# Weighted sums of an attention kernel taken per chunk of queries instead of per pair of chunks

### What is the reference?

```python
qkv = einsum('oc,bchw->bohw', w_qkv, x)          # 4 heads, d = 16, n = 3136 tokens
attn = softmax(einsum('bhdn,bhdm->bhnm', q, k) * d ** -0.5, axis=-1)
out = einsum('bhnm,bhdm->bhdn', attn, v)
return einsum('oc,bchw->bohw', w_proj, out) + x
```

### What does the change do?

A weigh step now takes one unit: the halves of the keys times the halves of the chunk's columns give the four 64x32 tiles, with 196 columns each. A bank holds the two chunks of a leg side by side, 196 columns each. There are 800 weigh steps per image instead of 400, each waiting for one exponential; ScalarE waits for a free ring buffer at every unit. The stores to DRAM write the same bytes, with rows of 196 floats. In the scheduler a step's result on TensorE counts as answered no earlier than those of all steps before it, and the two order strings that contain weigh steps are new.

```diff
-    "score": (("PE", 165),), "exp": (("ACT", 378),), "weigh": (("PE", 656),),
+    "score": (("PE", 165),), "exp": (("ACT", 378),), "weigh": (("PE", 330),),
...
-            needs[at("exp", u)].append((at("weigh", duo - EXP_RING // 2), None))
-        if u % 2 == 1:
-            needs[at("weigh", duo)] = [(at("exp", u), None)]
-            if tile == 0 and leg:
-                needs[at("weigh", duo)].append((at("copy", leg - 1), None))
+            needs[at("exp", u)].append((at("weigh", u - EXP_RING), None))
+        needs[at("weigh", u)] = [(at("exp", u), None)]
+        if tile == 0 and u % 2 == 0 and leg:
+            needs[at("weigh", u)].append((at("copy", leg - 1), None))
...
 IMAGE_ORDER = (
-    "MMsssMssMWssWsMssMWssWMsMWsssWMssMssWWMsWsMsssMMsWMWsMsWsMssWsWMsMsWsMsssMsWMssWMsWWsMsssMWsMWsssMWWsMssWsWMssMM"
...
+    "MsssMsMsWssWMssMWsWWMsWWMsWWMWsWsMWsssMWsMssMsWWMWssWsWMWsWsMWsWsWWMsWssMsWWMsWWMWWssWsMWMsMWsWsWMWWssWMWssWMWss"
...
 LAST_ORDER = (
-    "MsssMsMsWsWMsssMsWsMWssMssWsMsWsMWssMWssWsMssWMWssMsWsMsssWMssMWWssWMssWMssMsWssWWMssWMssWMssMWsssWMssWMssMsMsWs"
...
+    "MsssMsWMsWsWsWMWsMWssWsMsWsMWWsWWMsssWMWWssWMssMssMssWWMsWWMsWsMWWsWMWWsWsMsWWsWMsWWssMWsWMsWWssMsWWsMssWMsWsWMW"
...
-    lanes = [0, 0]
+    lanes, answered = [0, 0], 0
...
             for lane in [LANE[kind]] if kind in LANE else range(2):
                 lanes[lane] = ended
+            ended = answered = max(ended, answered)
...
-                for j in range(2):
-                    c = leg % 2 * 2 + j
-                    for s in range(2):
-                        p0 = CH * s + 32 * j
-                        sp.dma_start(scratch_parts[s, half, h, :, c * GTOK:(c + 1) * GTOK],
-                                     o_st[p0:p0 + D1 + 1, leg % 2, :]).then_inc(s_out_stored, 16)
+                for s in range(2):
+                    for t in range(2):
+                        p0 = CH * s + 32 * t
+                        dst = scratch_parts[s, half, h, :, leg % 2 * PAIR:(leg % 2 + 1) * PAIR]\
+                            .rearrange("d (j t n) -> d j t n", j=2, t=2)
+                        src = o_st[p0:p0 + D1 + 1, leg % 2, :].rearrange("d (j n) -> d j n", j=2)
+                        sp.dma_start(dst[:, :, t, :], src).then_inc(s_out_stored, 16)
...
-                if u >= EXP_RING and u % 2 == 0:
-                    act.wait_ge(s_pv_done, b * DUOS + u // 2 - EXP_RING // 2 + 1)
+                if u >= EXP_RING:
+                    act.wait_ge(s_pv_done, b * UNITS + u - EXP_RING + 1)
+                elif b:
+                    act.wait_ge(s_pv_done, b * UNITS + u - EXP_RING + 1)
...
-            def weigh(duo, b):
-                leg, kt = divmod(duo, TILES)
-                if kt == 0:
+            def weigh(u, b):
+                leg, kt = divmod(u // 2, TILES)
+                j = u % 2
+                if kt == 0 and j == 0:
                     pe.wait_ge(s_out_copied, b * LEGS + leg + 1)
                     if leg % 4 == 0:
                         pe.wait_ge(s_v_copied, b * 4 + leg // 4 + 1)
-                pe.wait_ge(s_exps, b * UNITS + 2 * duo + 2)
+                pe.wait_ge(s_exps, b * UNITS + u + 1)
                 for s in range(2):
-                    for j in range(2):
-                        p0 = CH * s + 32 * j
-                        last = mm(PS[p0:p0 + 32, PV_BANK, 0:GTOK], v_all[side(s), leg // 4, kt, :],
-                                  exps(2 * duo + j)[side(s), :], start=(kt == 0), stop=(kt == TILES - 1))
+                    for t in range(2):
+                        p0, n = CH * s + 32 * t, GTOK // 2
+                        last = mm(PS[p0:p0 + 32, PV_BANK, j * n:(j + 1) * n], v_all[side(s), leg // 4, kt, :],
+                                  exps(u)[side(s), t * n:(t + 1) * n],
+                                  start=(kt == 0 and j == 0), stop=(kt == TILES - 1 and j == 1))
                 last.then_inc(s_pv_done, 1)
```

More of the change, by code:

```diff
@@ L154, in layer0_needs @@
     for h in range(3):
-        left = [at("weigh", (4 * h + 4) * TILES - 1)] if attended else []
+        left = [at("weigh", (4 * h + 4) * TILES * 2 - 1)] if attended else []
         step(at("stack", h), *all_of("gqk", SIDE), *all_of("piece_s", SIDE), *left)
@@ L186, in attention_needs @@
         if u >= EXP_RING:
-            needs[at("exp", u)].append((at("weigh", duo - EXP_RING // 2), None))
-        if u % 2 == 1:
-            needs[at("weigh", duo)] = [(at("exp", u), None)]
-            if tile == 0 and leg:
-                needs[at("weigh", duo)].append((at("copy", leg - 1), None))
+            needs[at("exp", u)].append((at("weigh", u - EXP_RING), None))
+        needs[at("weigh", u)] = [(at("exp", u), None)]
+        if tile == 0 and u % 2 == 0 and leg:
+            needs[at("weigh", u)].append((at("copy", leg - 1), None))
     for leg in range(LEGS):
-        needs[at("copy", leg)] = [(at("weigh", leg * TILES + TILES - 1), None)]
+        needs[at("copy", leg)] = [(at("weigh", 2 * (leg + 1) * TILES - 1), None)]
         needs[at("store", leg)] = [(at("copy", leg), None)]
@@ L237 @@
-    "WsMsWsWMWMWH")
-LAST_ORDER = (
-    "MsssMsMsWsWMsssMsWsMWssMssWsMsWsMWssMWssWsMssWMWssMsWsMsssWMssMWWssWMssWMssMsWssWWMssWMssWMssMWsssWMssWMssMsMsWs"
[L240 to L252, removed]
@@ new lines @@
+    "MsssMsMsWssWMssMWsWWMsWWMsWWMWsWsMWsssMWsMssMsWWMWssWsWMWsWsMWsWsWWMsWssMsWWsMWWsMWWssWsMWMsMWsWsWMWWssWMWssWMss"
+    "MWssWMsWWsMsWssMWWsMsWsWssMWWssMWsqsMWWWWssMsWWssMWsWsqqsWWsMWsssWWsWMqWssMWWWsWMssWWMssWWMsWsMsMWssWWsMWWssHsWs"
+    "WMuMsWWMWMMWWWssWMWWFssWWvssppWsMWsWssWMMWsMsWsWsWMsMWsMsssMWWssMWsWsWMWsWsMsWsWsWMWWWMsWWMssWkskssWWWssFpMsWssW"
+    "tWMsWsMsWWsMWWsWMsWWsstkkWsWsWoWsssWpWsMWsWsstMssWMWWsMWstkkWsWssWWosWWMsvWsstWWsWssMtWjkkWssWWssosMWWsWMWWsWsMs"
+    "WWtsWMMssWWMWtksksWWsoWMssvtssWMMWsWsjsstkksWWoHMsWWssWWMWsWMWsWWssMtWMsWWMWssMWWsWsMWssMWssWWMsMsWsWsWMsWsMWsWs"
@@ new lines @@
+    "MWsWMsWsMWsstksskWWMsWsWWssWsWMWWWMsWsMWsWWssoWsMsWMsWMssMWssstWsMWWsWsWMkWtsWsWsMMWWsMWsWMWsssMsWWsMWssWMWWssMs"
+    "WsMWMWssksWvsWWsWMWWsWMsWWsMWssMWssWosWMstWMssMWWsjtsMWWMWWsMWssosWssHMWjsWsWsWMWsWsMWWWsWssMWMWssWWsMsWsMWssWMW"
+    "WsWsMWsWMsWWMWssgsWsWMsMWMsssWWMsWWsMssMsWsMsWWsMssWsMWWsWWsMsWMssWMWsWssMWWssMWMWWMsWsWsWMWsWsgWsMMWsWssWMWssWW"
+    "MWssWMWsWsWssMMWWWsssWMsWWsMWsWMWWssWsWMsWMWsMWsWWsWMsssWMsWsWMWsssMgsWsWMssgsWWsMsMWssWsWWMWWssMWsWMsssWMsWWWss"
+    "WWMWssWWMssWMsWWssHsWMWsWMWWMWMsWssaWMssMsWaaWMWsssMsaWMssWWWsWMsbbaWsWsMWsaWMsWWsMasWMWWsMssaWMWsWMsbbsWsWWsMsM"
@@ new lines @@
+    "WsWWMsWsMWWssWMssMsWsWMsWssMWsWWMsWWssMWWWsMssWWMsWsMWsWsWWMssWMsMWWWsssMWWsMWsMWWgsWMsssMsWWMsWsWMsWWssMWsWWMWW"
+    "sssgWMssMWWsWWsMWssWWsWssMWssMWWWMssWWMsWsWWsMsWsHsWsMWWMsssWMWMWWMssWWWsMWssMWWsMssWszzWssWsMsWWsWMWssyyMszzWss"
+    "WsWWWMssMsWsWsWMssWMsMWssWWMWssMWWWsMWsMsWsWsWMMWsssWWMWWsMsWWsWMWssWMWsWWsMsMWssMsWsWWsMWsWMWssWsMWssMWssWWMsWs"
+    "MssWWMWWMssWsMWsWsWMWWsMssWsWMWsWMWWWsMWssWMWssWMsWWssMWsWsMWsWsWMWssssWWMsWsWWMssMsWsHssMyWsMsWsWMWMWWssWsWMWsM"
+    "WsWsMWsWsWMsWsMsWWsMWWsMssMWMWsWsWMWMsssWWMsWsWMWssWWMssWsMssWMsWWsMWWWMWssWsMWWsWsMsWsWMWWssMsWsWMWssWMsWsWsWMs"
@@ new lines @@
+    "WMssWsMWWWMssWWWMssWsMssMWWsWsWMsWWMssMsWWsMWsssMWWWsWsMWWsMWsMssWsWWMWsssWsMWssWMWsWsWWMsMssWWsWMsWsWMWsWsHWsWs"
+    "MsWsMWsWWsMsMssWWMsWsWWMsWWsWMWsWssMWsMWWssWsMWMWsMsWssMWssWMWsWWsMsWWsMWsWWsMWssMWsWWMsssWWMsMssMsWsWsMMWsWsWsW"
+    "MWsWsMWsWWMssWWsWMsWWsMWsWsMsWssMWssMMsWWsWMssWMWsWsMssWMWsWMWssWsWWMMWMWsWWsMsWsMssMWsWWsWMsWWMssWWssWWsMsMsWWs"
+    "WsMsWsMsWWMWsWsWsMWsWWsMWMsWsMsssWMWWMWsWsWsMWsMWWsMWssWsWMWWsMWsssMWWWWMWWH")
+LAST_ORDER = (
+    "MsssMsWMsWsWsWMWsMWssWsMsWsMWWsWWMsssWMWWssWMssMssMssWWsMWsWMssWsWMWsWWsMsWWsWMsWWssMWsWMsWWssMsWWsMssWMsWsWsWMW"
+    "MssWWsMssWMWWsWMsWsWWMsMWsWssMWsWsMWWssWsWWsMsWWsHsWsWMsWsMWssWsWMWWMssWsMWsWWsMsWsWWMWsWMWssWWMssWsMWsWWsMssWWM"
+    "ssWWMWssWsMWWsWMWsssMssMWssMsWWMsWsWFssWsWMWWMWsWssWWMWssMWsMWsWWWssMWWMWssWsMWsWWsMWssMWWssMsWsMWsssMWWsWsMssWW"
+    "MssWMWWssMsWWsWMsWsWWMsWssMWWWssWMWsWMssWsMsWsWMssMsWWMsWMWssWWsWMWsWsMWWssWMWMsWssWFWsWMWssHWsWMsMsWssMWWssWWMs"
+    "WsMssWWMWsssWMsMWsWWMWsWsWMsssMWsWWsMWWWMsWWsMsWsWWsMsWWsMWssMWsWMWssWWsMsWWMssMWsWssMsWWMWsssWWMWsWsMWsWsMWssWW"
+    "MsWsMssMWWWsWMssWWMWsWsWMssWMsWWssMsWsWMsWWsWMsWssMWsWsWMsWWsMWsWMsWWssMWsMsWsMsWWsWMWssWMWsWsMsWWssMWssWsWWMWWs"
+    "sMWWsWHsWsMsWWsMWMsWsMsWsWWMWssWsWMWsMWssWWWMsssMWWsWsMssMWssWMWssWWsMWsMWssWWWMsWsWMssMWsWsMsWWMsWWWMWsssWMsWWs"
+    "MsWWsWMssWWsMWsWsMsWsWMsWsWsMsWWsMWsWsMsWsWsMWssMsWWWsMWsWsMsWMsWsWWsMWsWsMWsWsMWssMWssWsWMsWsWMsWWsMssMsWWMsWWM"
+    "sWWsWMsWWssMsWsWMssWMWssWWMssMWsWsMWsWWsWWsWMWsWHssMWsWsWMssWWMWssWWsMWsWMWssWsWMWsWWsMsWWsMssWMWssMWsssWMWWsMss"
+    "MWMsssWWMWsWWMssWWMsWsWsMWsWWsMWsWsWMsWWsWMssWMsWsWWsMWssMsWsMWsWWsMssWWMsWssMWWsWMWsWssWMsMsWsWsMWWWMWssWsMWsMW"
+    "ssWWMWssWWMsMssWWMsWssMWWssMsWsMWsWsWMWsWWMssWWWsMsWWMsWWssWMssWsWsMWWssWHsWsWMsWsMsWMsWWsWsWMsWsMWsWWWMsssWWMWs"
```

(13 more changed lines are left out.)

### What does the profiler show before the change?

One profiled execution on the slowest core, in us unless ns is written; L12 is line 12 of the kernel. 1 busy time (PEld: TensorE's weight loads), 2 busy tenths in 40 slices (PEclk: granted clock), 3 DMA queues, 4 the chain that ended last, 5 costly groups with the idle time before them and its releaser, 6 DMA issues.

```text
span 9177.6 us, 381164 instructions
## 1 busy us (share of the span) xinstructions
PE 8060.6 (88%) x171528; PEld 3795.0 (41%) x171528; DVE 7395.5 (81%) x9158; ACT 6347.8 (69%) x14066; POOL 852.6 (9%) x711
## 2 busy tenths in 40 slices
PE   3799898989889899898998889899898998889896
PEld 1344444444444444444444444444444444444443
DVE  2688888888888888888888888888888888888884
ACT  1367677776767767677776767767677776777776
POOL 3110101001010010100101010010100101010000
PEclk8799999999999999999999999999999999999998
DMA  1201111011110201111011110201111011110200
GB/s 33 44 18 26 38 21 40 10 26 38 26 37 8 46 18 26 38 20 41 10 26 39 25 37 9 43 21 26 37 19 40 13 26 39 21 40 9 39 18 24
DMA packets 144927, 255.32 MB, mean 28 GB/s; under 512 B 65834, under 2 KB 106410, under 8 KB 143162
## 3 DMA queue, kind: packets, MB, share of 16 engines
q1 hardware_dynamic: 143298, 230.94, 12.9%
HBM read 82.00 MB, written 57.23 MB: 15 GB/s over the span
## 4 chain that ended last, share of the span: by engine, by line
PE 67%; DVE 17%; ACT 8%; issue 3%; DMA 2%; SPq 2%; POOL 1%; ACTq 0%; POOLq 0%; DVEq 0%
PE PS L1361 23%; PE PS L1346 16%; PE PS L1201 14%; DVE small L989 14%; ACT exps L873 5%; PE PS L1242 4%; PE PS L1262 2%; PE PS L1294 1%; PE PS L1273 1%; PE PS L1303 1%; DVE small L1026 1%; DMA tok_unit<-in_query_ident 1%; DVE win_scores L1029 1%; PE PS L1232 1%; ACT win_probs_t L826 1%
## 5 line engine op out<-in xcount | busy, mean ns | idle before, releaser
L873 ACT ACTIVATE exps<-PS 128x392 f32<-128x392 f32 x12800 | 5478.2, 503 | 2078.0 <-PE PS L1346 1943.8
L989 DVE TENSOR_REDUCE small<-PS 128x1 f32<-128x784 f32 x6400 | 5901.8, 967 | 1075.3 <-PE PS L1201 1032.4
L1361 PE MATMUL PS<-exps,v_all 64*32 64x392 f32 x51200 | 4976.7, 498 | 44.5 <-ACT exps L873 22.8
L1346 PE MATMUL PS<-q_stack,k_stack 50*32 50x392 f16 x51200 | 3889.7, 333 | 357.6 <-ACT exps L873 225.5
L1201 PE MATMUL PS<-k_stack,q_stack 48*32 48x392 f16 x51200 | 3336.0, 333 | 290.5 <-DVE small L989 226.6
L1346 PEld LDWEIGHTS PS<-q_stack,k_stack 50*32 50x32 f16 x51200 | 1306.5, 91 | 2119.5 <-ACT exps L873 1495.3
L1361 PEld LDWEIGHTS PS<-exps,v_all 64*32 64x32 f32 x51200 | 1355.7, 106 | 717.6 <-issue 348.5
L1201 PEld LDWEIGHTS PS<-k_stack,q_stack 48*32 48x32 f16 x51200 | 999.2, 92 | 1377.5 <-DVE small L989 1001.1
L766 POOL TENSOR_TENSOR win_scores<-win_scores,small 128x784 f32<-128x784 f32 x256 | 384.8, 1504 | 2328.2 <-DVE small L1038 2328.2
L1242 PE MATMUL PS<-kmask,tok_unit 113*64 113x392 f32 (+1 forms) x2048 | 419.7, 541 | 53.2 <-DMA tok_unit<-in_query_ident 46.2
L1026 DVE TENSOR_REDUCE small<-PS 128x16 f32<-128x784 f32 x256 | 248.8, 972 | 236.7 <-PE PS L1242 236.7
(11 more groups left out here) (126 smaller groups left out, 3005.7 us busy)
## 6 DMA issues: line engine op xcount, KB each, us to landing
scratch_parts<-o_st SPq DMA_DIRECT2D x1024, 26.0 KB
q_stack<-tok_qk SPq DMA_DIRECT2D x256, 98.0 KB, 3.6
k_stack<-tok_qk SPq DMA_DIRECT2D x256, 98.0 KB, 4.2
kmask<-tok_unit SPq DMA_DIRECT2D x1024, 12.2 KB
att<-scratch_parts SPq DMA_DIRECT2D x68, 196.0 KB
att_upper<-scratch_parts SPq DMA_DIRECT2D x68, 196.0 KB
z_half<-scratch_z SPq DMA_DIRECT2D x34, 392.0 KB, 7.3
inv_sums<-scratch_rden SPq DMA_DIRECT2D x272, 49.0 KB, 2.0
```

What stands on the lines that cost most here:

```text
L873: nc.scalar.activation(exps(u), PS[:, u % SCORE_BANKS, 0:GTOK], ACT.Exp, scale=score_scale).then_inc(s_exps, 1)
L989: nc.vector.tensor_reduce(max_parts[:, n_:n_ + 1], slot(), op=ALU.max, axis=AX.XY)\
L1346: last = mm(PS[32 * r:32 * r + 32, u % SCORE_BANKS, 0:GTOK], k_stack[rows, h, k0:k0 + 32], q_stack[rows, h, c * GTOK:(c + 1) * GTOK], star ...
L1361: last = mm(PS[p0:p0 + 32, PV_BANK, 0:GTOK], v_all[side(s), leg // 4, kt, :], exps(2 * duo + j)[side(s), :], start=(kt == 0), stop=(kt == ...
```

### What were the times without the change?

| | |
|---|---|
| median of 3 runs | 9178.3 us (9174.58 to 9181.53) |
| profiled execution | 9179.55 us, span 9177.6 us |
| TensorE matmuls (PE) busy | 8060.6 us, 88% |
| TensorE weight loads (PEld) busy | 3795.0 us, 41% |
| VectorE (DVE) busy | 7395.5 us, 81% |
| ScalarE (ACT) busy | 6347.8 us, 69% |
| matmul instructions, and as many weight loads | 171,528 |
| mean granted TensorE clock | 0.974 of full speed |

### What was expected?

The prediction took no single engine as the bound, but how soon TensorE answers behind a weighted sum. 9178 - 210 (shorter waits) + 25 (doubled instructions) gave about 8990 us, range 8780 to 9270.

### Did it help?

Change in run time: -5.0%.

The kernel with the change takes 8718.31 us (median of 4 runs, 8718.02 to 8722.41) against 9179.08 us for the kernel before: 0.950 of the time, 95% interval 0.9483 to 0.9516, or 461 us less.

A forecast was written before the change was run, and what follows sets the result against it.

The forecast's parts named there:

- What bounds the kernel: Middle of the kernel: no single engine bounds it; what counts is how soon TensorE answers behind a weighted sum.
- Where the gain comes from: Scores or maxima products behind a weighted sum wait up to 0.33 us less; 210 us gained in all.
- The tenth: Share counted of 6,400 x 0.33 = 2.1 ms, once per pair of chunks; most hidden, as scores run beside the sums.
- The other benefit: Ring of exponentials: a buffer comes free per chunk; no separate size given.
- The cost of doubled instructions: TensorE: 51,200 more matmuls and as many weight loads, charged 25 us.
- The pace of the halves: TensorE's weighted sums: new halves go at the scores' pace, 0.16 us apart with loads hidden.
- The 0.65 us for a long weigh: TensorE: a weighted sum of two chunks, two groups of four matmuls 0.36 us apart, takes about 0.65 us.
- The warned-of case: Doubled instructions exceed TensorE's queue: 10 ns unhidden on a fifth of 102,400 costs 205 us, time 9280 us; slower 0.26.
- Stores in shorter rows off the path: Stores to DRAM, in shorter rows, are off the path; no cost charged.

### Why was the prediction wrong?

The main cause of the measured gain is TensorE's new order of steps, drawn up for an engine that answers in program order. The diff makes two changes at once. It cuts each weighted sum of two chunks (a "long weigh", 392 columns) into two "halves" of 196 columns, and it sets TensorE's steps in a new order, under a new line in the scheduler by which a step counts as answered no earlier than all steps before it ("the rule"; by the old rule a step counts as answered at its own end). With the long weighs of before, and rule and order taken from the change, the kernel took 8957 us, 227 of the 461 us. The halves add to this only where the order sets other steps between them: in the old order, side by side, they took 9324 us, 140 us more than the kernel before.

With long weighs and an order searched under the rule the kernel took 8386 us, 333 us faster than the change itself; the same search under the old rule gave 9101 us. Searching under the rule is thus worth 716 us with the same weighs, from one search of each kind.

- **What bounds the kernel: right.** The prediction said that no engine is full, and that what counts is how soon TensorE answers behind a weighted sum. VectorE's idle time ahead of its maxima sorts all the kernels as their times do (one profiled execution of each):

| kernel | time, us | VectorE idle ahead of the maxima, us |
|---|---|---|
| halves side by side, old order | 9324 | 1202 |
| long weighs with cut matmuls | 9244 | 1142 |
| before | 9179 | 1075 |
| halves one step apart, old order | 9149 | 1055 |
| long weighs, searched with the old rule | 9101 | 1027 |
| halves, searched with the old rule | 9016 | 920 |
| halves side by side, new order with the rule | 9002 | 797 |
| long weighs, new order with the rule | 8957 | 786 |
| the change without the rule | 8762 | 557 |
| the change | 8718 | 551 |
| long weighs, searched with the rule | 8386 | 367 |

- **Where the gain comes from: this step failed.** The prediction put the whole gain, 210 us, on the halves: an answer behind them comes up to 0.33 us sooner, counted for a tenth of the pairs of chunks. It gave the new order nothing, without a reason. But halves hardly gain in the old order: side by side they took 9324 us, 140 us more than before, and one step apart 9149 us, 32 us less. The missing term was the order, 227 us with long weighs alone. The tenth was a guess, and no run isolates it. The other benefit that the prediction named, a buffer of exponentials that comes free per chunk, doesn't show: ScalarE's waits that end with a weigh came to 85.5 us before and 125.9 us after.
- **Why an order can be worth that much.** Steps on other quadrants of the array run beside a weigh and, by their modelled ends, finish before it, but their signals (the semaphores that tell other engines) come only behind it: in the trace of before, 6,397 steps ended over 100 ns ahead of an earlier weigh, and their signals came 570 ns after their own end in the mean. The old rule knows nothing of this. The delay of a maxima product's signal behind its own end falls from 202 ns in the mean before to 120 ns with long weighs in the new order, and to 69 ns with the change; between the two searched orders of long weighs it falls from 197 to 101 ns. This delay is not the whole account. With long weighs in the old order and only their matmuls cut in two it fell to 130 ns as well, and that kernel was 60 us slower; and the fastest kernel has 101 ns where the change has 69 ns. What the cut steps lose instead was not settled.
- **The halves: right in kind, in this order.** In the new order, halves side by side took 9002 us and halves apart 8718 us. There the shorter step paid because other steps stood between the two halves. In the old order as well, setting them one step apart made the kernel 175 us faster than side by side, though barely faster than before.
- **The cost of doubled instructions: too low.** The prediction charged 25 us for 51,200 more matmuls and as many loads. With one wait and one signal per pair, and only the matmuls cut, the kernel took 60 us more. The pace of the halves, 0.16 us per group of four matmuls, was forecast rightly (0.16 to 0.17 us measured). The 0.65 us for a long weigh is not what the rows named for it show, which have its two groups 0.36 us apart; elsewhere in the same trace groups follow at 0.33 us (585.13 to 585.46), and two of these give it. The warned-of case, in which the doubled instructions turn the change into a loss, did not come for the change itself; it came for halves side by side in the old order (140 us).
- **Stores in shorter rows off the path** was not tested by a run of its own. In neither trace does ScalarE's copy of the sums wait for a store: its idle time just ahead of it is 23 us before and 43 us after, and nearly all of it ends with a weigh. The chain of waits passes through issuing the stores for 66 us after the change and 35 us before, so little can hang on them.

Measured one after the other from before, the terms are -227 us for the new order with its rule, +45 us for taking the weighs in halves side by side, and -283 us for setting the halves apart. They add up to -465 us, against -461 us measured directly, which is within the spread of the runs. Taken in another sequence the terms have other sizes, as the halves by themselves cost 140 us in the old order.

Open is what halves would give in an order searched the same way under the rule, which was not tried, and how far the result of a search varies from one search to the next.

### What carries over to other kernels?

When a diff brings a new order of an in-order engine beside a new step size, price the order as a term of its own: here it was half of the gain, and a better one was worth more than the whole change. Look in TensorE's timeline for a product whose modelled end lies well ahead of the moment when its consumer starts. If a longer step stands ahead of it in the program, the answer may come only behind that step, as it did here in all 6,397 cases; changing the order of the two costs no instruction. Cutting a step into shorter ones paid here when the order set other steps between the pieces (9002 to 8718 us in the new order); pieces left side by side cost 45 us in the new order and 140 us in the old.

### What did the runs show of the hardware that was not expected?

A score or maxima product that runs on other quadrants of the array than the weigh ahead of it, and has its modelled end first, answers only after that weigh: there was no exception in 6,397 steps of the trace before. In the trace after, 3,821 steps ended ahead of an earlier step of whatever kind, again without an exception. Their signals come 570 ns and 343 ns after their own ends in the mean, while in the trace of before the signal of the other steps comes 31 ns after its step's end in the median.

Cutting 51,200 matmuls in two, at the same columns streamed, brought 51,200 additional pairs of weight load and matmul and cost 60 us, or about 1.2 ns each, in a kernel whose TensorE was busy 88% of the span.
